# Three 16-head attentions in slots of two 32-row score units

## Chip, cores, metric

The kernel runs on one core of one Trainium2 chip. The metric is the device time of one execution in microseconds; less is better. Of three runs of the kernel before, the median is 2901.11 us (2893.4 to 2903.73). Units are us unless marked ns.

## What is computed

A decoder of four layers over x (32 batches x 128 positions x 128 features, f32). Each layer has a self-attention, a cross-attention and a feed-forward part, each behind a layer norm and with a residual add. The change touches three of these twelve stages, all attentions with 16 heads of 8 features:

```
L0a  self attention of layer 0: causal mask, scale 8^-0.5, output product WO
L0x  cross attention of layer 0: mask by (query, key), biases on q, k, v and the output, output product w_o
L2x  cross attention of layer 2: mask by key, biases on q, k, v, no output product

per batch and head:  scores = q_h k_h^T * scale + mask   (128 x 128)
                     out    = softmax(scores) v_h        (128 x 8)
x = x + concat(out) W_o
```

## The kernel before

All engines run the twelve stages in program order, each with its own hand-written sequence; semaphores join them. `x` stays in SBUF through the whole kernel. `attention16` (line 432) is the function of the three stages, and of a fourth, L3a, which the change doesn't touch.

**Groups, batches, units.** A stage works through NG = 8 groups of G = 4 batches. A group has 16 *units*: one unit is one batch and one *quad* of four heads, so 128 queries x 4 heads x 128 keys, which is one PSUM bank of 512 f32. Features 32j to 32j+31 belong to quad j. `all_groups` (L405) calls `units` per group; the body of group g also finishes group g-1 and prepares g+1.

**Path of a unit.** GpSimd (POOL) writes `kmask`, the batch's keys four times side by side, each copy zeroed but for the 8 feature rows of one head (L589). TensorE (PE) writes the mask bias into bank `S_BANK[j]` as a bf16 product with the identity (L615) and adds q times kmask, over 128 rows (L617). VectorE (DVE) takes the negated row maximum of the four heads (L793; in L0x L785, and L787 against a floor). ScalarE (ACT) takes four exponentials, each with its row sum (L746). PE transposes the four tiles (L625) into one of two banks, DVE copies them to `probsT` (L800). Once per batch PE forms the four quads' values in one bank by 16 products, each in its own 32 columns of the array (L642), and DVE forms the reciprocals of the row sums (L806, L808).

**Order.** In unit step u, PE issues the scores of unit u, then the transposes of unit u-3 (LAG = 3), and every fourth step the values. A score may enter its bank when the exponentials of unit u-4 are done. Between units each engine does its part of the group's other work, all of it through the one shared bank `M_BANK`: divisors (L680, copied by ACT at L754) and output product (L687) of group g-1, then of group g+1 the transposed layer norm (L387), q (L653), k (L659), v (L664), and in L0x the product of masked values (L672). DVE's parts are the copies of q and k (L837, L839) and v (L855, L858), the division (L864), the bias of the output (L868), the residual add (L875), statistics (L395) and the norm (L380).

**L0x only.** Fully masked rows need a term of their own: per batch DVE multiplies masked values by `e` (L816) and adds to the row sums (L819); PE adds the first to the output bank (L637).

## Time and profile before

| what | value |
|---|---|
| median of three runs | 2901.11 |
| the profiled execution: own time | 2893.23 |
| its span, first to last instruction | 2891.4 |
| mean granted TensorE clock | 0.912 |
| PE busy | 2320.5 (80%) |
| DVE busy | 2080.1 (72%) |
| ACT busy | 1579.9 (55%) |
| POOL busy | 1065.2 (37%) |
| score products L617 of L0a, L0x, L2x, busy | 131.2, 132.4, 130.7 |
| row maxima of L0a, L2x (L793), L0x (L785), busy | 88.0, 87.9, 87.3 |
| keys by mask on POOL (L589), L0a, L0x, L2x, busy | 129.3, 130.5, 129.4 |

How to read it: times are of one profiled execution. A matmul's own duration includes the way through the array, so the next one starts before it ends; what a stream costs is read from start to start. Clock 1.00 is the upper of the two levels (2.4 GHz), 0.50 the lower (1.2 GHz). L0a lasts from 27 to 310 us, L0x from 315 to 655, L2x from 1763 to 2040.

### The profile page before, as it was taken

Reading aid. Unit: us, or ns where it says so; the run is one execution under the profiler, and the core shown is the slowest. Engines: PE = TensorE matmul, PEld = TensorE weight load, DVE = VectorE, ACT = ScalarE, POOL = GpSimd, SP = SyncE. Lnnn points to the kernel's source line nnn. Section 1 sums busy time; section 2 is a strip of 40 time slices with the busy share of each in tenths; the row PEclk is TensorE's granted clock in tenths of the full one; section 3 lists DMA queues with packets and bytes.
Section 4 is the critical chain, followed back from the end, with each engine's and each line's share of the span. In section 5 each row is a group of like instructions: output and inputs, shape, how many; then the busy total and the mean of one; then the engine's idle time right before and its main releaser. Section 6 shows DMA issues by size and latency. Waiting matters only on the chain. (4 is left out here: it accounts for less than half of the span.)

```text
span 2891.4 us, 59552 instructions
## 1 busy us (share of the span) xinstructions
PE 2320.5 (80%) x16940; PEld 1530.6 (53%) x16940; DVE 2080.1 (72%) x6348; ACT 1579.9 (55%) x6701; POOL 1065.2 (37%) x1274
## 2 busy tenths in 40 slices
PE   5999798998998975267705888999868888799845
PEld 3666455556775654257703444666435554466633
DVE  6777799897886767612435766888778888566677
ACT  4777566663333432023305997777447777555557
POOL 4544455430000000773666665554245554000022
PEclk9999899999999976589957999999889999899977
DMA  6400000000000002188920000000000000000000
GB/s 207 157 1 1 23 23 23 22 1 1 1 1 1 1 30 89 52 251 270 287 60 13 1 1 23 16 15 8 1 1 2 2 1 1 22 16 15 8 7 23
DMA packets 94216, 121.14 MB, mean 42 GB/s; under 512 B 15696, under 2 KB 52112, under 8 KB 93712
## 3 DMA queue, kind: packets, MB, share of 16 engines
q1 hardware_dynamic: 76560, 84.87, 9.2%
q0 software_dynamic: 8192, 16.79, 2.0%
q10 hardware_dynamic: 9216, 16.78, 1.6%
q8 instruction: 81, 1.33, 0.2%
q14 instruction: 167, 1.37, 0.2%
HBM read 74.35 MB, written 44.04 MB: 41 GB/s over the span
## 5 line engine op out<-in xcount | busy, mean ns | idle before, releaser
L746 ACT ACTIVATE L0x_probs<-bank,L0x_nmax 128x128 f32<-128x128 f32 x512 | 181.2, 370 | 115.7 <-DVE L0x_nmax L787 115.6
L746 ACT ACTIVATE L3a_probs<-L3a_scored,L3a_nmax 128x128 f32<-128x128 f32 x512 | 198.9, 390 | 77.1 <-POOL L3a_nmax L571 75.7
L746 ACT ACTIVATE L0a_probs<-bank,L0a_nmax 128x128 f32<-128x128 f32 x512 | 181.1, 371 | 75.7 <-DVE L0a_nmax L793 72.2
L746 ACT ACTIVATE L2x_probs<-bank,L2x_nmax 128x128 f32<-128x128 f32 x512 | 181.1, 371 | 69.7 <-DVE L2x_nmax L793 69.0
L2152 ACT ACTIVATE L2a_probs<-bank,L2a_nmax 128x128 f32<-128x128 f32 x512 | 180.0, 424 | 24.2 <-DVE L2a_nmax L2195 20.2
L589 POOL TENSOR_TENSOR L0x_kmask<-L0x_kT,L0x_scaled_mask 128x512 f32<-128x512 f32 x128 | 130.5, 1043 | 147.8 <-DVE L0x_kT L837 110.5
L589 POOL TENSOR_TENSOR L0a_kmask<-L0a_kT,L0a_scaled_mask 128x512 f32<-128x512 f32 x128 | 129.3, 1040 | 132.2 <-DVE L0a_kT L839 100.2
L589 POOL TENSOR_TENSOR L2x_kmask<-L2x_kT,L2x_scaled_mask 128x512 f32<-128x512 f32 x128 | 129.4, 1042 | 110.7 <-DVE L2x_kT L837 94.2
L1402 POOL DMA_INDIRECT L1f_got<-slot_y,L1f_rows x128 | 122.0, 953 | 94.9 <-DMA slot_y<-L1f_y 55.6
L2069 POOL TENSOR_TENSOR L2a_vmask<-L2a_v,L2a_temperature 128x512 f32<-128x512 f32 x128 | 130.9, 1045 | 70.7 <-PE bank L2086 63.9
L617 PE MATMUL bank<-L3a_kmask,L3a_qT 128*128 128x512 f32 x256 | 137.8, 620 | 19.6 <-POOL L3a_kmask L589 18.8
L1392 POOL DMA_INDIRECT slot_x<-L1f_xn_all,L1f_rows x128 | 123.4, 964 | 78.3 <-DVE L1f_rows L1607 39.6
L1614 DVE COPY L1f_y<-bank 128x512 f32<-128x512 f32 x64 | 43.8, 689 | 146.8 <-PE bank L1480 143.7
L2458 ACT ACTIVATE L3x_probs<-bank,L3x_nmax 128x128 f32<-128x128 f32 x256 | 91.4, 385 | 104.7 <-DVE L3x_nmax L2501 104.7
L1091 ACT ACTIVATE L0f_relu<-bank 128x512 f32<-128x512 f32 x128 | 75.7, 597 | 120.7 <-PE bank L1045 120.1
L1054 PEld LDWEIGHTS bank<-w_L_ffn_W,L0f_h 128*128 128x128 f32 x1024 | 124.1, 192 | 29.7 <-issue 29.7
L589 POOL TENSOR_TENSOR L3a_kmask<-L3a_kT,L3a_scaled_mask 128x512 f32<-128x512 f32 x128 | 133.0, 1040 | 8.3 <-DVE L3a_kT L839 8.2
L2152 ACT ACTIVATION_READ_ACCUMULATOR L2a_probs<-bank,L2a_nmax 128x1 f32 x512 | 134.0, 264 | 0.0
L617 PE MATMUL bank<-L0x_kmask,L0x_qT 128*128 128x512 f32 x256 | 132.4, 599 | 0.0
L617 PE MATMUL bank<-L0a_kmask,L0a_qT 128*128 128x512 f32 x256 | 131.2, 594 | 0.0
L617 PE MATMUL bank<-L2x_kmask,L2x_qT 128*128 128x512 f32 x256 | 130.7, 592 | 0.0
L793 DVE TENSOR_REDUCE L0a_nmax<-bank 128x4 f32<-128x512 f32 x128 | 88.0, 687 | 57.0 <-PE bank L617 56.4
(678 smaller groups left out, 6871.1 us busy)
## 6 DMA issues: line engine op xcount, KB each, us to landing
slot_x<-zeros SPq DMA_DIRECT2D x64, 256.0 KB, 3.4
L1f_x_in<-slot_x SPq DMA_DIRECT2D x64, 256.0 KB
L1f_w_in<-L_ffn_keys SPq DMA_DIRECT2D x256, 64.0 KB
slot_y<-L1f_y ACTq DMA_DIRECT2D x64, 256.0 KB
L1f_values_w<-L_ffn_values SPq DMA_DIRECT2D x8, 512.0 KB, 6.3
x_res<-x SPq DMA_DIRECT2D x4, 512.0 KB, 5.6
w_L_ffn_W<-L_ffn_W SPq DMA_DIRECT2D x2, 1024.0 KB, 8.7
L0x_ctxT<-ctx_T SPq DMA_DIRECT2D x8, 256.0 KB, 3.1
```

Of the source, the lines that this page charges most:

```text
L589: nc.gpsimd.tensor_tensor(kmask[:, b % 2, j].rearrange("p (c k) -> p c k", c=PER), kT[:, a, batch(b)].unsqueeze(1).to_broadcast([128, PER, ...
L617: mm(S_BANK[j][:], lhsT=qT[:, a, batch(b)], rhs=kmask[:, b % 2, j], start=not masked, stop=True).then_inc(s_psum.sem, 1)
L746: done = nc.scalar.activation(probs[:, u % 4, batch(c)], src[:, batch(c)], ACT.Exp, bias=nmax[:, b, h:h + 1], accum_out=rsum[:, b, h:h + 1])
L793: v.tensor_reduce(nmax[:, b, heads], src, axis=AX, op=ALU.max, negate=True).then_inc(max_ready.sem, 1)
L1054: last = mm(Y_BANK[e % 2][:, batch(b)], lhsT=h[:, (2 * e + half) % 8, batch(b)], rhs=w2[:, e, half, :], start=(half == 0), stop=(half == 1))
L1091: nc.scalar.activation(relu[:, n % 4, :], H_BANK[n % 4][:], ACT.Relu).then_inc(relu_ready.sem, 1)
L1392: nc.gpsimd.indirect_dma_start(xs[h][:, :], bass.IndirectOffsetOnAxis(ap=rows[:, b * K + i:b * K + i + 1].bitcast(U32), axis=0), xn[:, bat ...
L1402: nc.gpsimd.indirect_dma_start(got[:, b % G_RING, i, :], None, ys[h][:, :], bass.IndirectOffsetOnAxis(ap=rows[:, b * K + i:b * K + i + 1]. ...
L1614: v.tensor_copy(y[:, n % Y_RING, :], Y_BANK[n % 2][:]).then_inc(y_ready.sem, 1)
L2069: nc.gpsimd.tensor_tensor(vmask[:, b % 2, j].rearrange("p (c k) -> p c k", c=PER), vv[:, a, batch(b)].unsqueeze(1).to_broadcast([128, PER, ...
L2152: done = nc.scalar.activation(probs[:, b % 2, j, batch(c)], S_BANK[j][:, batch(c)], ACT.Exp, bias=nmax[:, b, h:h + 1], accum_out=rsum[:, b ...
L2458: done = nc.scalar.activation(probs[:, u % 4, batch(ch)], S_BANK[r][:, batch(ch)], ACT.Exp, bias=nmax[:, b, i:i + 1], accum_out=rsum[:, b, ...
```

## The change

The three stages call a new function, `paired_attention16`; L3a keeps `attention16`. What it does:

- **Slots.** The step is a slot k of two units, 2k and 2k+1, eight slots to a group. PE issues both biases, both scores, then the transposes of the two units of slot k-1, then at most one step through the shared bank, then in odd slots the values of a batch. DVE takes both maxima, then makes both copies of slot k-1.
- **Score products over 32 rows.** Quad j multiplies only rows 32j to 32j+31 of q and of the keys, at row position 32j of the array.
- **One key product per batch.** Each 32-row part of `scaled_mask` now holds the pattern of its own four heads, so one POOL product serves all four quads.
- **Masked terms of L0x on POOL**, as three instructions, two batches behind; the product of masked values moves to slot 0 of its own group.
- The running order of the shared bank is norm, k, q, v in slots 4 to 7 (it was norm, q, k, v). Six more `affine_select` stand in the stage's preparation.

The old function against the new one, cut to its core (`-` is `attention16`, `+` is `paired_attention16`):

```diff
-        kmask = t("kmask", [128, 2, QUADS, PER * S])
+        kmask = t("kmask", [128, 2, PER * S])
...
-        scaled_mask = t("scaled_mask", [128, H])
+        scaled_mask = t("scaled_mask", [128, PER])
...
-            then(nc.gpsimd.affine_select(out=scaled_mask[:], in_=scaled_mask[:], compare_op=ALU.is_ge, fill=0.0, base=0,
-                                         pattern=[[-HD, H]], channel_multiplier=1))
...
+            for j in range(QUADS):
+                rows = scaled_mask[32 * j:32 * j + 32, :]
+                then(nc.gpsimd.affine_select(out=rows, in_=rows, compare_op=ALU.is_ge, fill=0.0, base=0,
+                                             pattern=[[-HD, PER]], channel_multiplier=1))
...
+        RUNNING_STEPS = (0, 2, 1, 3)
...
+                def masked_terms(g, a, b, first):
+                    if b == 0:
+                        pool.wait_ge(*z_ready.at(g, 1))
+                    if not (first and b == 0):
+                        pool.wait_ge(*av_psum.at(g, b))
+                    pool.wait_ge(*e_ready.at(g, b + 1))
+                    nc.gpsimd.tensor_tensor(ze[:, b, :].rearrange("p (h d) -> p h d", h=H),
+                                            z[:, a, batch(b)].rearrange("p (h d) -> p h d", h=H),
+                                            e[:, b, :].unsqueeze(2).to_broadcast([128, H, HD]), ALU.mult).then_inc(ze_ready.sem, 1)
+                    nc.gpsimd.tensor_tensor(extra[:], e[:, b, :], count[:, a, b:b + 1].to_broadcast([128, H]), ALU.mult)\
+                        .then_inc(extra_ready.sem, 1)
+                    pool.wait_ge(*extra_ready.at(g, b + 1))
+                    nc.gpsimd.tensor_tensor(rsum[:, b, :], rsum[:, b, :], extra[:], ALU.add).then_inc(sum_ready.sem, 1)
...
-                    for u in range(steps):
-                        b, j = u // 4, u % 4
...
-                        if not (first and u < 8):
-                            pool.wait_ge(*s_psum.at(g, u - 7))
...
-                        nc.gpsimd.tensor_tensor(kmask[:, b % 2, j].rearrange("p (c k) -> p c k", c=PER),
...
+                    for b in range(steps or 2):
+                        if steps:
...
+                            if not (first and b < 2):
+                                pool.wait_ge(*s_psum.at(g, 4 * b - 4))
+                            nc.gpsimd.tensor_tensor(kmask[:, b % 2].rearrange("p (c k) -> p c k", c=PER),
...
+                        if where_mask and not (first and b < 2):
+                            masked_terms(*before(g, a, b, 2, G), first)
...
-                def scores(g, a, u, first):
+                def scores(g, a, k, first):
+                    b, quads = k // 2, (2 * (k % 2), 2 * (k % 2) + 1)
+                    if k % 2 == 0:
+                        pe.wait_ge(*kmask_ready.at(g, b + 1))
...
-                    if not (first and u < 4):
-                        pe.wait_ge(*(decayed if decay else p_ready).at(g, u - 3))
+                    if not (first and k < 2):
+                        pe.wait_ge(*p_ready.at(g, 2 * k - 2))
...
-                        mm(S_BANK[j][:], lhsT=p.ident_bf[:], rhs=bias.unsqueeze(1).to_broadcast([128, PER, S]),
-                           start=True, stop=False)
-                    mm(S_BANK[j][:], lhsT=qT[:, a, batch(b)], rhs=kmask[:, b % 2, j],
-                       start=not masked, stop=True).then_inc(s_psum.sem, 1)
+                        for j in quads:
+                            mm(S_BANK[j][:], lhsT=p.ident_bf[:], rhs=bias.unsqueeze(1).to_broadcast([128, PER, S]),
+                               start=True, stop=False)
+                    for j in quads:
+                        part = slice(32 * j, 32 * j + 32)
+                        mm(S_BANK[j][:], lhsT=qT[part, a, batch(b)], rhs=kmask[part, b % 2, :], start=not masked, stop=True,
+                           tile_position=(32 * j, 0)).then_inc(s_psum.sem, 1)
...
+                    for k in range(steps or 4):
+                        if steps:
+                            scores(g, a, k, first)
+                        if k == 0 and where_mask and steps and not first:
+                            front(g, a, 4)
+                        if k == 3 and not first:
+                            outputs(g - 1)
+                        if (steps or k < 1) and not (first and k < 1):
+                            h, ha, hk = before(g, a, k, 1, PAIRS)
+                            transposes(h, ha, 2 * hk, first)
+                            transposes(h, ha, 2 * hk + 1, first)
...
+                            if k >= 4:
+                                front(g + 1, 1 - a, RUNNING_STEPS[k - 4])
+                        if k % 2 == 1 and not (first and k < 3) and (steps or k == 1):
+                            h, ha, hk = before(g, a, k, 3, PAIRS)
+                            values(h, ha, hk // 2, first)
...
-                def masked_terms(g, a, b):
...
-                    v.scalar_tensor_tensor(rsum[:, b, :], e[:, b, :], count[:, a, b:b + 1], rsum[:, b, :],
-                                           ALU.mult, ALU.add).then_inc(sum_ready.sem, 1)
...
+                            row_max(g, a, 2 * k, first)
+                            row_max(g, a, 2 * k + 1, first)
+                        if k == 2 and not first:
+                            divided(g - 1)
+                        if (steps or k < 1) and not (first and k < 1):
+                            h, ha, hk = before(g, a, k, 1, PAIRS)
+                            copy_out(h, ha, 2 * hk, first)
+                            copy_out(h, ha, 2 * hk + 1, first)
+                            if k % 2 == 0:
+                                reciprocals(h, hk // 2)
...
```

How the order of instructions moves, at two places. First PE in L0a, the last group, its first four units: before, `L615` is the bias, `L617` the score, `L625` four transposes, `L642` the values.

```order
L615 MATMUL bank<-L0a_score_bias,ident_bf 128x512
L617 MATMUL bank<-L0a_kmask,L0a_qT 128x512
L625 MATMUL bank<-ident,L0a_probs 128x128 x4
L615 MATMUL bank<-L0a_score_bias,ident_bf 128x512
L617 MATMUL bank<-L0a_kmask,L0a_qT 128x512
L625 MATMUL bank<-ident,L0a_probs 128x128 x4
L615 MATMUL bank<-L0a_score_bias,ident_bf 128x512
L617 MATMUL bank<-L0a_kmask,L0a_qT 128x512
L625 MATMUL bank<-ident,L0a_probs 128x128 x4
L615 MATMUL bank<-L0a_score_bias,ident_bf 128x512
L617 MATMUL bank<-L0a_kmask,L0a_qT 128x512
L625 MATMUL bank<-ident,L0a_probs 128x128 x4
```

The same four units with the change (`L1095` bias, `L1099` score over 32 rows, `L1107` transposes, `L1124` values, `L1164` divisors):

```order
L1095 MATMUL bank<-L0a_score_bias,ident_bf 128x512 x2
L1099 MATMUL bank<-L0a_kmask,L0a_qT 128x512 x2
L1107 MATMUL bank<-ident,L0a_probs 128x128 x8
L1095 MATMUL bank<-L0a_score_bias,ident_bf 128x512 x2
L1099 MATMUL bank<-L0a_kmask,L0a_qT 128x512 x2
L1107 MATMUL bank<-ident,L0a_probs 128x128 x8
L1124 MATMUL bank<-L0a_probsT,L0a_vpad 32x128 x16
L1164 MATMUL bank<-ident,L0a_rrep 128x128 x4
```

The two scores of a slot stand next to each other, and the transposes behind them are those of the slot just before, where they were those of three units before.

Second DVE in L0x, towards the end of a group, one unit step of the old order with its masked terms (`L816`, `L819`), copy and reciprocals:

```order
L785 TENSOR_REDUCE L0x_rowmax<-bank 128x4
L787 TENSOR_SCALAR L0x_nmax<-L0x_rowmax,L0x_nfloor 128x4
L816 TENSOR_TENSOR L0x_masked_v_scaled<-L0x_masked_v,L0x_e 128x128
L819 SCALAR_TENSOR_TENSOR L0x_rsum<-L0x_e,L0x_count,L0x_rsum 128x16
L800 COPY L0x_probsT<-bank 128x512
L806 RECIPROCAL L0x_rrec<-L0x_rsum 128x16
L808 COPY L0x_rrep<-L0x_rrec 128x128
```

One slot of the new order there:

```order
L1254 TENSOR_REDUCE L0x_rowmax<-bank 128x4
L1256 TENSOR_SCALAR L0x_nmax<-L0x_rowmax,L0x_nfloor 128x4
L1254 TENSOR_REDUCE L0x_rowmax<-bank 128x4
L1256 TENSOR_SCALAR L0x_nmax<-L0x_rowmax,L0x_nfloor 128x4
L1269 COPY L0x_probsT<-bank 128x512 x2
L1275 RECIPROCAL L0x_rrec<-L0x_rsum 128x16
L1277 COPY L0x_rrep<-L0x_rrec 128x128
```

The masked terms have left DVE for POOL, and two maxima with their floors now stand ahead of two copies.

## Rows read from the trace of the kernel before

**Rows 1.** Busy time per engine over six groups each: L0a, L0x, L2x.
```profile
core 0: us, PE busy (x) PEld busy (x) DVE busy (x) ACT busy (x) POOL busy (x), PEclk, DMA share, GB/s
63.91:266.66 202.75, 202.38 (x1609) 129.96 (x1608) 160.47 (x319) 149.90 (x781) 97.12 (x96) 1.00 0.19 71
358.10:602.86 244.76, 221.48 (x1707) 144.30 (x1705) 224.02 (x554) 155.33 (x811) 119.36 (x114) 0.99 0.06 20
1791.42:1996.14 204.72, 200.30 (x1585) 127.03 (x1584) 166.46 (x337) 149.58 (x781) 109.07 (x108) 1.00 0.05 16
```
**Rows 2.** Timeline, PE, one unit of L0a (start, us, instructions).
```profile
104.64 0.60 PE L625 MATMUL bank<-ident,L0a_probs 128*128 128x128 f32 x4
105.08 0.38 PE L615 MATMUL bank<-L0a_score_bias,ident_bf 128*128 128x512 bf16 x1
105.29 1.02 PE L617 MATMUL bank<-L0a_kmask,L0a_qT 128*128 128x512 f32 x2
106.15 0.60 PE L625 MATMUL bank<-ident,L0a_probs 128*128 128x128 f32 x4
```
**Rows 3.** Timeline, L3x: two biases, then 64-row products in pairs.
```profile
2531.61 0.59 PE L2358 MATMUL bank<-L3x_score_bias,ident_bf 128*128 128x512 bf16 x2
2532.14 1.16 PE L2363 MATMUL bank<-L3x_kT,L3x_qT 64*128 64x128 f32 x16
2533.23 1.98 PE L2341 MATMUL bank<-L3x_xnT,w_L_xattn_Wq 128*128 128x512 f32 x4
```
**Rows 4.** Timeline, L1a: 32-row products in pairs, and what follows.
```profile
952.28 0.71 PE L1697 MATMUL bank<-L1a_qk 32*128 32x128 f32 x8
952.92 1.05 PE L1745 MATMUL bank<-L1a_ones,L1a_sq 128*128 128x1 f32 x8
```
**Rows 5.** Timeline, L0a: DVE maximum and copy, then ACT's unit.
```profile
127.42 0.68 DVE L793 TENSOR_REDUCE L0a_nmax<-bank 128x4 f32<-128x512 f32 x1
128.02 0.68 DVE L800 COPY L0a_probsT<-bank 128x512 f32<-128x512 f32 x1
...
128.13 0.37 ACT L746 ACTIVATE L0a_probs<-bank,L0a_nmax 128x128 f32<-128x128 f32 x1 [0.70 <-DVE L0a_nmax L793]
...
128.49 0.36 ACT L746 ACTIVATE L0a_probs<-bank,L0a_nmax 128x128 f32<-128x128 f32 x1
...
129.43 0.21 ACT L746 ACTIVATION_READ_ACCUMULATOR L0a_probs<-bank,L0a_nmax 128x1 f32 x1
```
**Rows 6.** Groups by line, DVE, L0x, the same six groups but for 5 us.
```profile
L785 DVE TENSOR_REDUCE L0x_rowmax<-bank 128x4 f32<-128x512 f32 x94 | 64.1, 682 | 14.2 <-PE bank L617 13.5
L787 DVE TENSOR_SCALAR L0x_nmax<-L0x_rowmax,L0x_nfloor 128x4 f32<-128x4 f32 x95 | 31.0, 326 | 3.4
L816 DVE TENSOR_TENSOR L0x_masked_v_scaled<-L0x_masked_v,L0x_e 128x128 f32<-128x128 f32 x24 | 12.1, 502 | 0.0
L819 DVE SCALAR_TENSOR_TENSOR L0x_rsum<-L0x_e,L0x_count,L0x_rsum 128x16 f32<-128x16 f32 x24 | 10.1, 420 | 0.0
```
**Rows 7.** Tiles of L0x: ns min/median/max, first and last start.
```profile
L787 DVE TENSOR_SCALAR L0x_nmax<-L0x_rowmax,L0x_nfloor x128: 228/231/1084, 327.3 to 645.4; 128x4 f32<-128x4 f32 x128
L589 POOL TENSOR_TENSOR L0x_kmask<-L0x_kT,L0x_scaled_mask x128: 1031/1039/1158, 320.3 to 627.8; 128x512 f32<-128x512 f32 x128
```
**Rows 8.** Small POOL instructions: L3a by tile, L2f by line.
```profile
L571 POOL TENSOR_TENSOR L3a_nmax<-L3a_rowmax,L3a_minus x128: 201/202/203, 2163.8 to 2446.6; 128x4 f32<-128x4 f32 x128
L1244 POOL TENSOR_TENSOR L2f_sums<-L2f_halves 128x128 f32<-128x128 f32 x32 | 14.9, 464 | 2.5
```
**Rows 9.** Timeline: POOL's preparations and the DVE steps behind them.
```profile
2.80 0.92 POOL L114 TENSOR_SCALAR_AFFINE_SELECT table_quarter<-table_quarter 32x1 f32<-32x1 f32 x4
...
26.46 0.29 POOL L509 TENSOR_SCALAR_AFFINE_SELECT L0a_score_bias<-L0a_score_bias 128x128 bf16<-128x128 bf16 x1
...
27.28 1.11 DVE L380 TENSOR_SCALAR L0a_xn<-x_res,ln_scale,ln_shift 128x128 f32<-128x128 f32 x4
```
**Rows 10.** Windows: L1a but its ends, L3x but its ends, L1a's first 20 us.
```profile
925.00:1045.00 120.00, 115.51 (x1170) 73.06 (x1174) 92.11 (x295) 48.14 (x67) 0.00 (x0) 0.95 0.00 1
2500.00:2675.00 175.00, 164.63 (x1242) 111.22 (x1239) 117.90 (x306) 104.57 (x427) 0.00 (x0) 0.98 0.05 16
...
905.00:925.00 20.00, 16.73 (x79) 7.93 (x80) 8.90 (x26) 6.33 (x10) 0.00 (x0) 0.71 0.01 1
```

More of the change, by code:

```diff
@@ L2849 @@
 STAGES = [
-    lambda p: attention16(p, "L0a", "L0_attn_WQ", "L0_attn_WK", "L0_attn_WV", "L0_attn_WO", scale=HD ** -0.5, causal=True),
-    lambda p: attention16(p, "L0x", "L0_xattn_w_q", "L0_xattn_w_k", "L0_xattn_w_v", "L0_xattn_w_o", cross=True,
+    lambda p: paired_attention16(p, "L0a", "L0_attn_WQ", "L0_attn_WK", "L0_attn_WV", "L0_attn_WO", scale=HD ** -0.5, causal=True),
+    lambda p: paired_attention16(p, "L0x", "L0_xattn_w_q", "L0_xattn_w_k", "L0_xattn_w_v", "L0_xattn_w_o", cross=True,
                           b_q="L0_xattn_b_q", b_k="L0_xattn_b_k", b_v="L0_xattn_b_v", b_o="L0_xattn_b_o",
@@ L2858 @@
     lambda p: channel_attention(p, "L2a"),
-    lambda p: attention16(p, "L2x", "L2_xattn_Wq", "L2_xattn_Wk", "L2_xattn_Wv", cross=True, b_q="L2_xattn_bq",
+    lambda p: paired_attention16(p, "L2x", "L2_xattn_Wq", "L2_xattn_Wk", "L2_xattn_Wv", cross=True, b_q="L2_xattn_bq",
                           b_k="L2_xattn_bk", b_v="L2_xattn_bv", key_mask=True),
```

331 lines of the change are left out of this document (added).

## The prediction

> **What bounds the kernel now.** I read the page first: PE leads with 80% of the span, but the change touches three stages of twelve, so the share over the whole says little. The windows over six groups of each stage are the view that decides [rows 1]. POOL's count gives the groups: 96 key products are six groups of 16. A group of L0a lasts 202.75/6 = 33.8 us with PE busy 99.8% of it, DVE 79%, ACT 74%. L2x lasts 34.1, PE 98%. Both are bound by PE's issue. L0x lasts 40.8; there DVE is busy 37.3 a group and PE 36.9, so the two wait for each other, DVE a little more in demand.
>
> What a unit costs PE is read from start to start [rows 2]: transposes 0.44 (104.64 to 105.08), bias 0.21, score 0.86 (105.29 to 106.15), together 1.51, so 3.02 for two units.
>
> **PE's slot.** Two 32-row score products side by side are not in these stages, but two other stages hold the pattern. In L3x, 16 records of 64-row products (eight pairs of 128 columns) take 2532.14 to 2533.23 = 1.09 us [rows 3]. L617's two records of 512 columns take 0.86, so one record of 128 columns is 0.107; sixteen in a row would be 1.72, eight pair steps are 0.86. So the pairs do overlap, and 0.23 comes on top. In L1a eight 32-row records take 0.64 (952.28 to 952.92) [rows 4]: four pair steps are 0.43, and again 0.21 is on top. I take 0.20 for what stands on top inside the run (a weight load that can't be hidden at the start, and draining at the end), 0.10 for draining before it (bias to first product is 0.53 for two biases of 0.43 [rows 3]) and 0.10 for the exposed load of the first full-array instruction behind (L2341: four records at 0.43 would end after 1.88, they take 1.98 [rows 3]).
>
> A slot is then biases 0.43, drain 0.10, scores as a pair 0.86, 0.20, transposes 0.88, exposed load 0.10: **2.57 instead of 3.02**. That is 0.45 x 8 = 3.6 us of PE per group. The other PE work (values, projections, divisors, outputs) keeps its count and its form. PE's need becomes 33.8 - 3.6 = 30.2 in L0a, 30.5 in L2x and, from its busy time there, 36.9 - 3.6 = 33.3 in L0x. The pair at 512 columns is my extrapolation from 128; its ends are full overlap (0.86) and none (1.71), and I take 0.86, since both neighbours overlap fully.
>
> The Trainium skill, "TensorE: Matmul & The Clock Gate", Part 3, gives a pack of row tiles as one matmul's duration plus about 4 ns per further tile, with no price for going in and out. By that alone the slot would be 2.17 and PE's saving 6.8 a group; the rows above with their 0.4 of switching decide against it.
>
> **The chain inside a slot.** Slots shorten the distance: transposes follow one slot behind instead of three units. Laid out for L0a from the slot's start T: the scores' last record starts at T+1.06 and ends 0.59 later, T+1.65. Maximum one 0.69, maximum two 0.60 further on (DVE starts are 0.60 apart [rows 5]). ACT's unit takes 128.13 to 129.64 = 1.51, with 1.38 from unit to unit (four starts 0.34 apart) [rows 5]. So the first unit's exponentials are done at T+3.9, the second's at T+5.35. PE stands at the second set of transposes 2.12 after the start of slot k+1. After a bare slot of 2.57 that is T+4.69: PE waits **0.65**. After a slot with extra work (values 1.1, a projection 0.9) it waits nothing. Slot 0 of L0a and L2x is bare (0.65 in slot 1); slot 2 is bare too, but the outputs in slot 3 stand ahead of the transposes and cover it; slot 4 has only the norm's transposes, 0.2 is left in slot 5, where the key product also waits some 0.25 for ACT's copy of the norm. Sum of waits about 1.0. **Group of L0a 31.1, of L2x 31.4**: 2.7 each, 22 us per stage.
>
> **L0x.** DVE loses the masked terms, (12.1+10.1)/6 = 3.7 a group [rows 6]. It also loses collisions: the small L787 takes 231 ns at its median but up to 1084, about the 1039 of a POOL key product [rows 7], and 326 on average [rows 6]. POOL's key products fall from 16 to 4 a group, so I take the median: 16 x 0.095 = 1.5. DVE's need goes from 37.3 to 32.1, plus 0.6 between L785 and L787 (3.4/6). PE's is 33.3. The group before was 3.5 above its larger need, mostly DVE waiting for PE at the maximum; I keep half, 1.7, because PE now has both scores ready ahead of DVE's heavy slots 3 and 4, and get **35.0**: 5.8 x 8 = 46 us. The bounds are 33.3 (nothing lost) and 36.8 (all of it kept).
>
> **POOL** gets ze, extra and sum: 0.46 + 0.20 + 0.20 by the nearest instructions [rows 8], some 1.2 with the waits between, per batch. It gives up 12 x 1.04 per group, so it has room. Behind these three stand the mask conversions for the next group and the next key product, needed two slots later, and DVE's reciprocals wait for the sum: by the same laying out, with 0.93 for a maximum and its floor, `e` is ready 4.3 after DVE's slot begins, the sum at 5.5, and the reciprocals come at about 7: covered by 1.5. If that cover went, 1.5 a batch would be DVE time. SP's loads keep their wait. The k before q order puts k_ready two slots earlier; nothing waits for it now (PE's wait for the keys is already small), so it is worth nothing. The masked-value product in slot 0 makes L0x's bare slot a full one.
>
> **Preparation.** Six more affine selects at 0.23 [rows 9] with gaps 0.27: 1.6 us. In L0a POOL ended at 26.75, DVE started its norm at 27.28, so 1.1 comes through; in all three stages I take 3 (0 to 5).
>
> **Clock.** L0a and L2x ran at 1.00. L1a, with 32-row pairs, had 0.95 although PE was busy 96%; L3x, with 64-row pairs, 0.98 [rows 10]. I take 0.98 for the two PE-bound stages, 2% of 500 us = 10.
>
> **Sum:** 22 + 22 + 46 - 3 - 10 = 77. The profiled execution took 2893.23, so 2816 against it; it stood 8 below the median of the runs, and the forecast for a median is 2901 - 77 = **2824**.
>
> **Rivals.**
> - *The chain costs more.* Half the slots wait 0.65 on ACT instead of one: groups of 32.8 and 33.1, and L0x at 37. Gain 8+8+30 = 46, less 3: 2858. For it: ACT's two units take 2.76 of a slot, DVE's extras in slots 2 to 6 push maxima back. Against: PE's mean slot is 3.8. Chance 0.16.
> - *It costs nothing.* Needs alone, 30.2, 30.5, 33.3: 29+29+60-3 = 115, 2786. Chance 0.09.
> - *The clock falls* (ends slower). If the three stages got a mean clock c, PE needs (30.2+30.5+33.3)/c for three groups that took 108.7; from c = 0.86 down it is a loss. At 0.80 it is 117.5, 8 x 8.8 + 3 = 73 slower: 2974. For it: L1a's 0.95, and 0.71 in its first 20 us at PE 84% busy [rows 10]. Against: its middle, at 96%, never came near 0.86. The Trainium skill, same page, Part 4, says that the full clock doesn't engage for transpose-mode work; transposes go from 29% of a slot to 34%, and by that rule alone this rival would be likelier, but L0a with its 29% held 1.00. Chance 0.08, of it 0.05 slower.
> - *The pair doesn't overlap at 512 columns* (ends slower). Slot 3.42, 0.40 over now: 3.2 a group in L0a and L2x, about 1 in L0x: 59 + 3 slower, 2963. Against: rows 3 and 4 overlap. Chance 0.03.
>
> **Numbers.** The forecast's case has 0.64. Its own range, by the bounds of L0x (14 either way), the waits and the clock, is 2800 to 2850. The range to 2786 below and 2866 above takes in most of the first two rivals. A measurement of this kernel can tell about 0.5% (14.5 us) from no change. Faster by more: the forecast, nearly all of the first two rivals: 0.88. Within: 0.05. Slower: 0.07.
>
> **What would show it.** Right: the two score records of a slot starting within 0.01 of each other; slot starts 2.6 apart where nothing else stands; groups near 31 and 35; L0x's floor instruction near 231 ns on average; clock above 0.95. Wrong: score records one after the other; PE waiting for ACT's exponentials in most slots; DVE waiting for POOL's sum in L0x; a clock under 0.9 in any of the three stages.

## The result and the profile after

| | median | of the runs | ratio |
|---|---|---|---|
| before | 2898.34 | 2893.4 to 2903.73 | |
| with the change | 2824.35 | 2819.19 to 2831.36 | 0.9746, 95% interval 0.9717 to 0.9775 |

The forecast was 2824 in a range of 2786 to 2866. The kernel became 74 us faster. The profiled execution took 2819.19 (span 2817.5); over it PE is busy 2232.0 us (2320.5 before), DVE 2047.1 (2080.1), POOL 804.2 (1065.2), and the granted clock is 0.908.

The same view as [rows 1], windows over six groups of L0a, L0x and L2x:

```profile
core 0: us, PE busy (x) PEld busy (x) DVE busy (x) ACT busy (x) POOL busy (x), PEclk, DMA share, GB/s
57.90:244.60 186.70, 178.26 (x1640) 102.39 (x1632) 161.27 (x320) 145.37 (x784) 24.95 (x24) 1.00 0.24 91
330.80:548.00 217.20, 200.56 (x1710) 116.21 (x1707) 204.82 (x506) 150.43 (x812) 65.20 (x114) 0.98 0.07 23
1730.50:1918.90 188.40, 177.25 (x1616) 99.06 (x1608) 163.79 (x337) 145.24 (x782) 37.40 (x36) 1.00 0.06 18
```

| us a group | before | forecast | after |
|---|---|---|---|
| L0a | 33.8 | 31.1 | 186.70/6 = 31.1 |
| L0x | 40.8 | 35.0 | 217.20/6 = 36.2 |
| L2x | 34.1 | 31.4 | 188.40/6 = 31.4 |

POOL's 24 key products in six groups of L0a are one a batch (96 before). The clock was 1.00 in the two PE-bound stages. From stage start to stage start, L0a fell from 290.3 to 267.4, L0x from 343.6 to 306.2, L2x from 283.9 to 263.7: 22.9 + 37.4 + 20.2 = 80.5. The two spans differ by 73.9; the rest is scatter of stages that the change doesn't touch, L3a (308.7 and 312.4) and L1f (423.9 and 426.7) above all. A group of L3a took 36.5 in the profiles of before, e2, e4 and e7 and 37.1 or 37.2 in the others, so that difference isn't the change's.

PE's timeline in L0a answers to [rows 2] and [rows 4]. It shows the values that end slot 7, the bare slot 0, and slot 1 up to its second set of transposes, then the second set of slot 5. The last line is the first two score records of slot 0 by themselves.

```profile
220.68 1.08 PE L1124 MATMUL bank<-L0a_probsT,L0a_vpad 128*32 128x128 f32 x32
221.69 0.60 PE L1095 MATMUL bank<-L0a_score_bias,ident_bf 128*128 128x512 bf16 x2
222.23 1.13 PE L1099 MATMUL bank<-L0a_kmask,L0a_qT 32*128 32x512 f32 x4
223.29 1.10 PE L1107 MATMUL bank<-ident,L0a_probs 128*128 128x128 f32 x8
224.22 0.59 PE L1095 MATMUL bank<-L0a_score_bias,ident_bf 128*128 128x512 bf16 x2
224.75 1.13 PE L1099 MATMUL bank<-L0a_kmask,L0a_qT 32*128 32x512 f32 x4
225.82 0.66 PE L1107 MATMUL bank<-ident,L0a_probs 128*128 128x128 f32 x4
227.15 0.66 PE L1107 MATMUL bank<-ident,L0a_probs 128*128 128x128 f32 x4 [0.67 <-ACT L0a_probs L1228]
...
242.24 0.66 PE L1107 MATMUL bank<-ident,L0a_probs 128*128 128x128 f32 x4 [0.74 <-ACT L0a_probs L1228]
```
```profile
222.23 0.70 PE L1099 MATMUL bank<-L0a_kmask,L0a_qT 32*128 32x512 f32 x2
```

Read from start to start, the bare slot 0 is biases with the passage into the 32-row form 0.54 (221.69 to 222.23), the four score records 1.06, transposes 0.93: 2.53, against a forecast of 2.57. Four records of a 512-column product one after the other would need 4 x 0.43 = 1.72 (two need 0.86 in [rows 2]), and the first record of each score starts at 222.23, so the two scores do run side by side. In slot 1 PE then waits 0.67 for the exponentials of slot 0's second unit; forecast was 0.65. In slot 5 it waits 0.74, where 0.2 was forecast.

DVE in L0x, by line, over the same six groups, against [rows 6], and the tile of the floor instruction against [rows 7]:

```profile
L1254 DVE TENSOR_REDUCE L0x_rowmax<-bank 128x4 f32<-128x512 f32 x96 | 65.7, 684 | 6.9 <-PE bank L1099 5.9
L1256 DVE TENSOR_SCALAR L0x_nmax<-L0x_rowmax,L0x_nfloor 128x4 f32<-128x4 f32 x96 | 26.8, 279 | 3.4
L1277 DVE COPY L0x_rrep<-L0x_rrec 128x128 f32<-128x128 f32 x24 | 11.1, 462 | 0.8
L380 DVE TENSOR_SCALAR L0x_xn<-x_res,ln_scale,ln_shift 128x128 f32 x24 | 8.0, 393 | 0.0
```
```profile
L1256 DVE TENSOR_SCALAR L0x_nmax<-L0x_rowmax,L0x_nfloor x128: 229/229/1092, 305.5 to 585.7; 128x4 f32<-128x4 f32 x128
```

DVE's idle time before the maximum fell from 14.2 to 6.9, of which it waited for PE 13.5 and 5.9. The floor instruction is at 279 ns on average, not at its median of 229, and near 231 was one of the prediction's signs of being right: L0x's DVE still meets POOL. One such meeting, DVE's line and POOL's:

```profile
404.19 0.62 DVE L1256 TENSOR_SCALAR L0x_nmax<-L0x_rowmax,L0x_nfloor 128x4 f32<-128x4 f32 x1
403.74 1.04 POOL L1063 TENSOR_TENSOR L0x_kmask<-L0x_kT,L0x_scaled_mask 128x512 f32<-128x512 f32 x1 [9.49 <-DVE L0x_kT L1295]
```

The floor ends at 404.81, the key product at 404.78. Of the 96 floors of the six groups 16 are lengthened. Thirteen met a key product and end 0.02 to 0.04 after it; three met a mask conversion of 1.95 and end 1.3 before it does. Nine of the 24 `rrep` copies are lengthened, six by a key product and three by a mask conversion (`masked_k`), and end 0.08 or 0.09 after it. DVE is busy 204.82/6 = 34.1 a group, 94% of it. The waits over the same window (who waits for whom: total, times, longest) show that PE isn't free either:

```profile
ACT L0x_probs L1228 <- DVE L0x_nmax L1256: 66.0, 42, 2.0
POOL L0x_masked_v_scaled L1046 <- ACT L0x_e L1233: 66.0, 18, 4.7
...
PE bank L1107 <- ACT L0x_probs L1228: 14.5, 28, 0.7
```

### The profile page after: what moved, and what is told of

Same layout as the page of the kernel before. It is cut to its first block and busy times, and to the rows that moved or that the text cites. A ratio compares the mean times of both kernels' runs of the same rounds, so it can differ in the third digit from the quotient of the medians.

```text
span 2817.5 us, 58974 instructions
## 1 busy us (share of the span) xinstructions
PE 2232.0 (79%) x16936; PEld 1422.0 (50%) x16940; DVE 2047.1 (73%) x6284; ACT 1560.2 (55%) x6701; POOL 804.2 (29%) x1100
## 5 line engine op out<-in xcount | busy, mean ns | idle before, releaser
L617 PE MATMUL bank<-L3a_kmask,L3a_qT 128*128 128x512 f32 x256 | 137.9, 621 | 22.3 <-POOL L3a_kmask L589 22.1
L1851 POOL DMA_INDIRECT slot_x<-L1f_xn_all,L1f_rows x128 | 123.5, 964 | 79.1 <-DVE L1f_rows L2066 40.4
L1513 PEld LDWEIGHTS bank<-w_L_ffn_W,L0f_h 128*128 128x128 f32 x1024 | 124.1, 192 | 29.7 <-issue 29.4
L589 POOL TENSOR_TENSOR L3a_kmask<-L3a_kT,L3a_scaled_mask 128x512 f32<-128x512 f32 x128 | 133.0, 1040 | 8.4 <-DVE L3a_kT L839 8.4
L1976 ACT ACTIVATE L1f_xT<-bank 128x512 f32<-128x512 f32 x64 | 38.2, 597 | 163.7 <-PE bank L1923 153.7
L2545 PE MATMUL bank<-L2a_vmask,L2a_k 128*128 128x512 f32 x256 | 125.4, 612 | 2.6 <-ACT L2a_probs L2611 2.6
L779 DVE CUSTOM_DVE_ANT_0 L3a_scored<-bank,L3a_decay 128x128 f32<-128x128 f32 x512 | 117.5, 284 | 9.8 <-issue 9.5
L1513 PE MATMUL bank<-w_L_ffn_W,L0f_h 128*128 128x128 f32 x1024 | 124.3, 275 | 0.0
L1504 PE MATMUL bank<-L0f_xnT,w_L_ffn_W 128*128 128x512 f32 x256 | 122.8, 603 | 0.0
L1923 PE MATMUL bank<-ident,L1f_x_in 128*128 128x128 f32 x256 | 43.5, 295 | 87.6 <-DMA L1f_w_in<-L_ffn_keys 87.3
```

The lines of the kernel that those rows point to most:

```text
L589: nc.gpsimd.tensor_tensor(kmask[:, b % 2, j].rearrange("p (c k) -> p c k", c=PER), kT[:, a, batch(b)].unsqueeze(1).to_broadcast([128, PER, ...
L617: mm(S_BANK[j][:], lhsT=qT[:, a, batch(b)], rhs=kmask[:, b % 2, j], start=not masked, stop=True).then_inc(s_psum.sem, 1)
L779: done = v.tensor_tensor_reduce(out=scored[:, u % 4, batch(c)], in0=S_BANK[j][:, batch(c)], in1=decay_m[:], scale=1.0, scalar=-3e38, op0=A ...
L1504: mm(H_BANK[n % 4][:], lhsT=w1[:, e, 128 * half:128 * half + 128], rhs=xnT[:, a, :], start=True, stop=True)\
L1513: last = mm(Y_BANK[e % 2][:, batch(b)], lhsT=h[:, (2 * e + half) % 8, batch(b)], rhs=w2[:, e, half, :], start=(half == 0), stop=(half == 1))
L1851: nc.gpsimd.indirect_dma_start(xs[h][:, :], bass.IndirectOffsetOnAxis(ap=rows[:, b * K + i:b * K + i + 1].bitcast(U32), axis=0), xn[:, bat ...
```

## The experiments

Each is the changed kernel, or the one before, with one thing different. The first four shared a chip (before 2901.81, 2893.53 to 2906.55), the last four another (before 2901.63, 2897.17 to 2907.55). Groups are the mean of six from each profile. 

| run | median | ratio, 95% interval | L0a | L0x | L2x |
|---|---|---|---|---|---|
| e1_pairs_128 | 2879.13 | 0.9927 (0.9902 to 0.9952) | 33.2 | 41.2 | 33.0 |
| e2_units_32 | 3007.39 | 1.0370 (1.0340 to 1.0400) | 38.7 | 41.6 | 38.2 |
| e3_split | 2991.72 | 1.0309 (1.0262 to 1.0355) | 38.3 | 40.2 | 37.8 |
| e5_values_first | 2795.00 | 0.9640 (0.9614 to 0.9665) | 30.1 | 35.6 | 29.9 |
| e4_masked_dve | 2828.21 | 0.9752 (0.9733 to 0.9771) | 31.1 | 36.9 | 31.4 |
| e6_spare_keys | 2841.59 | 0.9779 (0.9751 to 0.9808) | 31.3 | 38.4 | 31.4 |
| e7_both | 2797.15 | 0.9635 (0.9616 to 0.9654) | 30.1 | 35.4 | 30.0 |
| e8_values_first_b | 2799.10 | 0.9646 (0.9623 to 0.9668) | 30.1 | 35.7 | 29.9 |

**e1_pairs_128: the slots and POOL's masked terms without the 32-row scores.** Scores run over 128 rows, and POOL makes four key products a batch again.

```diff
                     for j in quads:
-                        part = slice(32 * j, 32 * j + 32)
-                        mm(S_BANK[j][:], lhsT=qT[part, a, batch(b)], rhs=kmask[part, b % 2, :], start=not masked, stop=True,
-                           tile_position=(32 * j, 0)).then_inc(s_psum.sem, 1)
+                        mm(S_BANK[j][:], lhsT=qT[:, a, batch(b)], rhs=kmask[:, b % 2, j], start=not masked,
+                           stop=True).then_inc(s_psum.sem, 1)
```

> The changed kernel's slots and masked terms on POOL, but scores over all 128 rows with four zeroed key products per batch, as before the change. My sum (the gain of L0a and L2x is PE issue time that the 32-row pair saves): two units cost PE 3.02 again, groups of L0a and L2x go back to 33.8 and 34.1 (from 31.0 and 31.3), L0x, with only the masked terms off DVE and the POOL collisions back, to about 38.5 from 36.3; total about 2885. Rival (the order in slots or the lighter POOL makes the gain): groups stay near 31, total near 2825.

The order alone took 0.6 from a group of L0a and 1.1 from one of L2x. In L0x, order and masked terms on POOL together took nothing from a group (41.2 against 40.8; at a granted clock of 1.00 its groups took 40.5, and those of before 40.4 to 41.0). The kernel gained 23 us, more than the groups show: from stage start to stage start L0a, L0x and L2x took 282.4, 337.3 and 276.9, 21 us less, so a part was won in the first and last groups, which the six don't hold. The rest of the 74 comes with the 32-row scores and the single key product. L0x came out above its expectation of 38.5, for reasons that DVE's lines there (341 to 589 us) name:

```profile
L1253 DVE TENSOR_SCALAR L0x_nmax<-L0x_rowmax,L0x_nfloor 128x4 f32<-128x4 f32 x96 | 31.1, 324 | 3.4
L1257 DVE TENSOR_SCALAR L0x_eshift<-L0x_nmax 128x16 f32<-128x16 f32 x24 | 13.7, 572 | 0.8
L1272 DVE RECIPROCAL L0x_rrec<-L0x_rsum 128x16 f32<-128x16 f32 x24 | 5.9, 245 | 10.2 <-POOL L0x_rsum L1050 10.2
```

With four key products ahead of each masked sum the sum comes late, and the reciprocals wait 10.2 us in six groups, 1.7 a group. `eshift` is at 572 ns where it is at 175 in the change, another 1.6 a group. In the changed kernel the reciprocals don't wait: the cover that the prediction named holds there. It depends on where the key products stand, not only on their number, for e6 has as many as e1, three of the four behind the masked terms, and its reciprocals don't wait either.

**e2_units_32: the order of before, each unit's score over 32 rows, one key product a batch.** No score has a partner.

```diff
-                    mm(S_BANK[j][:], lhsT=qT[:, a, batch(b)], rhs=kmask[:, b % 2, j],
-                       start=not masked, stop=True).then_inc(s_psum.sem, 1)
+                    part = slice(32 * j, 32 * j + 32)
+                    mm(S_BANK[j][:], lhsT=qT[part, a, batch(b)], rhs=kmask[part, b % 2, :],
+                       start=not masked, stop=True, tile_position=(32 * j, 0)).then_inc(s_psum.sem, 1)
```

> The order of the kernel before, with its masked terms on DVE, but each unit's scores over 32 rows and one key product per batch. A 32-row product without a neighbour saves nothing and pays both switches of the array. My sum: a unit costs PE 0.21 + 0.10 + 0.86 + 0.20 + 0.44 + 0.10 = 1.91 against 1.51, so 6.4 more per group: L0a 40.2, L2x 40.5, L0x about 44; total about 3028, slower by 4 to 5%. Rival (the switches are cheap, the gain is the lighter POOL): total at or under 2898.

**e3_split: the changed kernel, but bias, score, bias, score** in a slot, so that the second bias parts the two scores.

```diff
-                        for j in quads:
+                    for j in quads:
+                        if masked:
                             mm(S_BANK[j][:], lhsT=p.ident_bf[:], rhs=bias.unsqueeze(1).to_broadcast([128, PER, S]),
                                start=True, stop=False)
-                    for j in quads:
                         part = slice(32 * j, 32 * j + 32)
```

> The changed kernel, but each slot issues bias, score, bias, score, so the two 32-row scores are no neighbours. My sum: no overlap (0.86 more) and one more passage into and out of 32-row form (0.40 more), 1.26 per slot, 10.1 per group, of which the 1.0 of waits on ACT is got back: L0a and L2x near 40.2, L0x near 44.5; total near 3035. If switching were free, 0.86 per slot alone: L0a and L2x near 37, L0x near 40; total near 2955. If the pair did not overlap in the changed kernel in the first place, nothing or only the switches: L0a near 33.

PE's timeline of the one and of the other, a unit and a slot of L0a:

```profile
164.75 0.38 PE L1103 MATMUL bank<-L0a_score_bias,ident_bf 128*128 128x512 bf16 x1
165.06 1.12 PE L1106 MATMUL bank<-L0a_kmask,L0a_qT 32*128 32x512 f32 x2
166.12 0.66 PE L1114 MATMUL bank<-ident,L0a_probs 128*128 128x128 f32 x4
166.61 0.38 PE L1103 MATMUL bank<-L0a_score_bias,ident_bf 128*128 128x512 bf16 x1
```
```profile
159.04 0.39 PE L1096 MATMUL bank<-L0a_score_bias,ident_bf 128*128 128x512 bf16 x1
159.36 1.12 PE L1099 MATMUL bank<-L0a_kmask,L0a_qT 32*128 32x512 f32 x2
160.41 0.39 PE L1096 MATMUL bank<-L0a_score_bias,ident_bf 128*128 128x512 bf16 x1
160.73 1.12 PE L1099 MATMUL bank<-L0a_kmask,L0a_qT 32*128 32x512 f32 x2
161.79 1.10 PE L1107 MATMUL bank<-ident,L0a_probs 128*128 128x128 f32 x8
162.72 0.38 PE L1096 MATMUL bank<-L0a_score_bias,ident_bf 128*128 128x512 bf16 x1
```

A *passage* is here what PE pays, beyond the columns that stream, for going from full-array work into 32-row work and back. A score alone over 32 rows takes 1.06 from its start to the transposes (165.06 to 166.12), and so did two side by side (222.23 to 223.29 above). The partner is free. A unit of e2 is 1.86 long against 1.51 in [rows 2], so one passage into the 32-row form and back costs 0.35; a slot of e3 is 3.68 against 0.43 + 1.72 + 0.88 = 3.03 without passages, 0.65 for two, 0.33 each; the slot of the change is 2.53 against 2.17, 0.36 for one. Three orders, one price. What makes the change pay in L0a is that a slot buys 0.86 of overlap for a single 0.36. Without the partner, 16 passages a group at 0.35 are 5.6, and e2's L0a is in fact 4.9 slower than before. Both kernels came out better than expected (3028 and 3035). In L0a a good half of that is the passage, which had been taken at 0.40: 16 x 0.05 = 0.8 of the 1.5 missing a group in e2, 16 x 0.07 = 1.1 of the 1.9 in e3. L0x missed by more (41.6 for 44, 40.2 for 44.5), because there PE took over as the bound and its idle time went: in e3 it is busy all of the 241.45 us of six groups, and at 246.72 of 249.74 in e2.

```profile
406.09:647.54 241.45, 241.45 (x1722) 129.81 (x1711) 207.68 (x506) 153.07 (x812) 66.11 (x114) 1.00 0.07 20
```

**e5_values_first: in odd slots the values of a batch stand ahead of the slot's transposes,** to cover the 0.67 in slot 1.

```diff
+                        if k % 2 == 1 and not (first and k < 3) and (steps or k == 1):
+                            h, ha, hk = before(g, a, k, 3, PAIRS)
+                            values(h, ha, hk // 2, first)
                         if (steps or k < 1) and not (first and k < 1):
...
-                        if k % 2 == 1 and not (first and k < 3) and (steps or k == 1):
-                            h, ha, hk = before(g, a, k, 3, PAIRS)
-                            values(h, ha, hk // 2, first)
```

> The changed kernel, but in odd slots the values of a batch stand ahead of the transposes instead of behind them. If PE's only losses in L0a and L2x are its waits for ACT's second unit behind a bare slot (slots 1 and 5, 0.65 and 0.2 to 0.5), the values fill them: L0a 30.1 to 30.3, L2x 30.3 to 30.6, 14 to 16 us less together; L0x is bound by DVE and stays within 0.5 a group; total near 2808. Rival (the wait only moves, since transposes and copies come 1.1 later in odd slots): within 5 us of 2824.

29 us faster than the change (0.9640 against 0.9746, each against the kernel before on its own chip) and beyond its expectation of 2808; its repeat on the second chip (e8) gave 2799.1. L0a and L2x came down by 1.0 and 1.5 a group, L2x below its expected 30.3 to 30.6. PE's waits for ACT over six groups fell from 8.4 to 1.6 us in L0a, where 3.1 of waits for DVE came in their place, and from 10.9 to 3.6 in L2x. From stage start to stage start the three stages took 3.5, 8.9 and 8.9 less than in the change. PE's timeline, slots 1, 2 and 5 of a group of L0a:

```profile
191.75 0.73 PE L1124 MATMUL bank<-L0a_probsT,L0a_vpad 128*32 128x128 f32 x20
192.41 1.09 PE L1107 MATMUL bank<-ident,L0a_probs 128*128 128x128 f32 x8
...
196.25 0.66 PE L1107 MATMUL bank<-ident,L0a_probs 128*128 128x128 f32 x4 [0.23 <-ACT L0a_probs L1228]
...
206.47 1.08 PE L1124 MATMUL bank<-L0a_probsT,L0a_vpad 128*32 128x128 f32 x32 [0.52 <-DVE L0a_probsT L1269]
```

The transposes of slot 1 no longer wait; 0.23 is left in slot 2, and in slot 5 the values now wait 0.52 for DVE's copies. L0x gained 0.6 a group, just beyond the 0.5 that was expected at most.

> The kernel of the earlier run with the values ahead of the transposes in odd slots, once more, as the reference on the same chip for the kernel that also moves the output bias: 2795 within 5.

**e4_masked_dve: L0x's masked terms back on DVE,** two instructions a batch, as in `masked_terms` of the kernel before.

```diff
-                        if where_mask and not (first and b < 2):
-                            masked_terms(*before(g, a, b, 2, G), first)
...
+                            if where_mask and k % 2 == 0:
+                                masked_terms(h, ha, hk // 2)
```

> The changed kernel with L0x's masked terms back on DVE (two instructions a batch), all else as in the change. Theory (L0x is DVE-bound after the change, 94% busy at 36.2 us a group): DVE gets back the 3.7 us a group that rows 6 showed and loses the collisions with POOL's ze, extra and sum; a group of L0x goes from 36.2 to 38 or 39, the kernel to about 2840 to 2848; L0a and L2x keep 31.0 and 31.3. Rival 1 (the collisions with POOL's masked terms cost DVE as much as the terms themselves): L0x stays within 0.5 of 36.2, the kernel at 2824 within 4. Rival 2 (PE's need bounds L0x, and DVE's 94% is slack that closes up): L0x rises by less than 1, the kernel below 2832.

The expectation of 38 to 39 for L0x missed. The group is 36.9, 0.65 longer, which is 5 us, and the two medians can't be told apart. Those are rival 2's numbers, but not its reason: DVE's busy share went from 94% to 97%, and e6 below shows that DVE's time does cost something here. Windows of L0x, six groups, then DVE's lines, then a stretch of its timeline:

```profile
327.20:548.30 221.10, 199.40 (x1709) 114.52 (x1708) 213.69 (x553) 150.64 (x812) 47.50 (x42) 1.00 0.07 22
```
```profile
L1239 DVE TENSOR_SCALAR L0x_nmax<-L0x_rowmax,L0x_nfloor 128x4 f32<-128x4 f32 x96 | 25.3, 264 | 3.4
L1260 DVE COPY L0x_rrep<-L0x_rrec 128x128 f32<-128x128 f32 x24 | 8.8, 368 | 0.8
L1268 DVE TENSOR_TENSOR L0x_masked_v_scaled<-L0x_masked_v,L0x_e 128x128 f32<-128x128 f32 x24 | 8.3, 344 | 0.0
L1271 DVE SCALAR_TENSOR_TENSOR L0x_rsum<-L0x_e,L0x_count,L0x_rsum 128x16 f32<-128x16 f32 x24 | 7.9, 328 | 0.0
```
```profile
440.83 0.29 DVE L1268 TENSOR_TENSOR L0x_masked_v_scaled<-L0x_masked_v,L0x_e 128x128 f32<-128x128 f32 x1
441.03 0.23 DVE L1271 SCALAR_TENSOR_TENSOR L0x_rsum<-L0x_e,L0x_count,L0x_rsum 128x16 f32<-128x16 f32 x1
441.17 1.28 DVE L1252 COPY L0x_probsT<-bank 128x512 f32<-128x512 f32 x2
```

Three things make the terms cheaper on DVE than [rows 6] said. Beside a POOL with few key products their means fall from 502 and 420 ns to 344 and 328. Their records overlap with their neighbours': from start to start the pair takes 441.17 - 440.83 = 0.34, where the two durations add up to 0.52. And other DVE instructions are shorter than in the change: the norm (L380), which there stood beside the masked terms, has 341 ns for 393, and `rrep` has 368 for 462. `rrep` had met key products and mask conversions, not the masked terms, so for it the move only shifted what stands beside it. DVE's busy time rises by (213.69 - 204.82)/6 = 1.5 a group, not by 3.7, and of the 1.5 less than half reaches the group.

**e6_spare_keys: three further key products a batch on POOL,** into a tile that nobody reads. The kernel's output doesn't depend on them.

```diff
+                        if steps:
+                            then = Chain(pool, spare_steps, g)
+                            then.n = 3 * b
+                            for _ in range(3):
+                                then(nc.gpsimd.tensor_tensor(kspare[:].rearrange("p (c k) -> p c k", c=PER),
+                                                        kT[:, a, batch(b)].unsqueeze(1).to_broadcast([128, PER, S]),
+                                                        scaled_mask[:].unsqueeze(2).to_broadcast([128, PER, S]), ALU.mult))
```

> The changed kernel with three more key products per batch on POOL, into a tile that nobody reads; they stand behind the masked terms, so POOL is as busy as before the change, 12.5 us a group more, while PE and DVE keep their instructions and order. Theory (POOL's products beside DVE lengthen DVE's instructions, which matters only where DVE bounds): L0a and L2x rise by at most 0.3 a group, L0x by 1.5 to 3 (the floor instruction's mean from 279 ns to 330 or more), together 15 to 28 us: about 2840 to 2850. Rival 1 (no collisions of weight, POOL's load is free in every stage): 2824 within 4, floor instruction within 10 ns of 279. Rival 2 (the fall in DVE's time is worth much in the PE-bound stages too, through later maxima and exponentials): L0a and L2x rise by 1 or more a group, over 2855.

The direction held: L0a and L2x rose by 0.2 and 0.0, L0x by 2.2 a group, and its stage from 306.2 to 323.0. It isn't certain that all of the 2.2 is POOL's: four of the six groups took 37.7, which is 1.5 more than the change's mean, and the other two 40.9 (at a granted clock of 0.92) and 39.0. The change's six took 35.4 to 36.7. The medians differ by 17 us, but one of the four runs took only 2827.58 and the two intervals overlap, so the cost is read from the profile alone. The same lines of DVE in L0x:

```profile
L1263 DVE TENSOR_REDUCE L0x_rowmax<-bank 128x4 f32<-128x512 f32 x96 | 65.4, 681 | 3.6 <-PE bank L1108 2.9
L1278 DVE COPY L0x_probsT<-bank 128x512 f32<-128x512 f32 x97 | 62.1, 680 | 0.0
L1265 DVE TENSOR_SCALAR L0x_nmax<-L0x_rowmax,L0x_nfloor 128x4 f32<-128x4 f32 x96 | 40.7, 424 | 3.4
L1286 DVE COPY L0x_rrep<-L0x_rrec 128x128 f32<-128x128 f32 x24 | 13.5, 563 | 0.8
L380 DVE TENSOR_SCALAR L0x_xn<-x_res,ln_scale,ln_shift 128x128 f32 x24 | 8.7, 423 | 0.0
```

With POOL busier, the floor goes from 279 to 424 ns and `rrep` from 462 to 563, while the maximum and the copy, which read PSUM, stay at 681 and 680. So POOL's key products cost DVE time in some of the instructions whose tensors lie in SBUF alone: the floor, `rrep` and the norm. The reciprocals (242 and 237) and the statistics (280 and 279) lie there too and didn't grow. It costs the kernel something only where DVE is near its limit: in L0a DVE's busy time rose as well, by 0.5 a group, and the group by 0.2. Between e1's L0x and the change's lie 5.0 a group; by this run 1.5 to 2.2 of them go to the key products. What the 32-row scores alone are worth in L0x wasn't run.

**e7_both: values first, and L0x's output bias added on POOL.**

```diff
+                def output_bias(g):
+                    for b in range(G):
+                        last = nc.gpsimd.tensor_tensor(rows_of_x(p, g, b), rows_of_x(p, g, b), w[b_o][:], ALU.add)
+                    last.then_inc(bias_added.sem, 1)
...
+                        if b == 0 and not first and b_o:
+                            output_bias(g - 1)
```

> The changed kernel with two edits: the values stand ahead of the transposes in the odd slots (as in the run that gave 2795), and the addition of the output bias to x in L0x is done on POOL, one batch behind the masked terms of slot 0, instead of on DVE. Theory (DVE bounds L0x): DVE gives up some 0.9 us a group, the group of L0x falls from 35.6 to about 34.8, the kernel to about 2789; L0a and L2x stay at 29.9. Rival 1 (the four additions on POOL collide with DVE's instructions, or POOL's masked sum comes later and DVE's reciprocals wait for it): L0x at 35.6 or above, 2795 to 2800.

DVE's busy time in six groups of L0x is 198.76, 204.65 without the move (e5), 1.0 less a group. The group is 35.4 against 35.6 and 35.7, 0.2 less, where 0.8 less was expected; the whole stage took 302.1 in this profile, which is of the slowest of the five executions, against 297.3 and 299.4. The medians 2797.15 and 2799.10 on the same chip can't be told apart, and they lie where rival 1 put them. As in e4, only a small part of what is taken from DVE arrives in the group. Of these two kernels e5 is the simpler one, and I keep it.

## Why the prediction was right, and where it was off

- **PE's slot.** 2.57 forecast, 2.53 measured, by the same parts: 0.53 and 0.54 into the scores, 1.06 and 1.06 for the scores, 0.98 and 0.93 for the transposes. Carrying the price over from the 128-column pairs of two other stages [rows 3, 4] to 512 columns was sound, since what stands on top of the overlap came out alike: 0.20 inside the run at 512 columns, 0.21 and 0.23 at 128. The rule that the prediction set against it (the Trainium skill, "TensorE: Matmul & The Clock Gate", Part 3) gives a slot of 2.17; the 0.36 that the trace adds to it is the passage.
- **The chain.** Laid out from the slot's start it gave the second unit's exponentials at 5.35 and 0.65 of wait in slot 1; the trace has them done at 5.40 (221.69 to 227.09) and 0.67 of wait. The terms that the prediction wrote down add up to 5.23 (1.65 + 0.69 + 1.51 + 1.38), and the trace has some 0.1 more between a maximum's end and ACT's start, so the 5.35 was better than its own sum. Slot 5 was mis-sized: 0.2 of wait (and 0.25 for a key product) forecast, 0.74 measured. So PE waits for ACT 8.4/6 = 1.4 a group in L0a and 10.9/6 = 1.8 in L2x, not 1.0, and it is busy 29.7 and 29.5, not 30.2 and 30.5. The two misses cancel, and L0a (31.1) and L2x (31.4) came out as forecast to the digit, which is partly luck. Rival 1, half of the slots waiting, is wrong for these two stages: two slots of eight wait in L0a, three in L2x. In L0x PE waits for ACT 28 times in six groups, in nearly five slots of eight, and there the group did come out above its forecast.
- **L0x.** 35.0 forecast, 36.2 measured, which is 1.2 x 8 = 10 us too much gain. The term that failed is DVE's need: forecast 32.1, measured 34.1. PE's was right (33.3 forecast; busy 33.4). The prediction's sum stood on the larger need, PE's 33.3; in fact DVE's is the larger, which is 0.8 of the 1.2, and 2.1 instead of 1.7 on top of it is the other 0.4. Of DVE's saving, 3.7 was for the masked terms and 1.5 for the floor's collisions. The floor gave (325 - 279) x 16 = 0.7 instead of 1.5, because POOL's key products and mask conversions still meet 16 of 96 floors (35 before), and those it meets are no shorter for it (0.42 to 0.71 us, 0.32 to 0.86 before). `rrep` at 462 ns and the norm at 393 stand above the 318 and 341 of before, by 4 x 0.14 + 4 x 0.05 = 0.8: the nine `rrep` that meet POOL last 0.62 to 1.11 us, where eleven lasted 0.36 to 0.44. These two are 1.6 of the 2.0. The last 0.4 is overlap: DVE's lines in the windows of before and after add up to 250.2 and 224.4 against busy times of 224.02 and 204.82, so 6.6 of overlap between lines went. Of it 3.9 is the copies, which now overlap each other (66.2 and 62.3 for as many), and the other 2.7, 0.45 a group, left with the masked terms: their 3.7 was durations, of which a part lay over their neighbours. The bounds given for L0x, 33.3 to 36.8, held it.
- **Half of the wait kept.** The 1.7 on top of the larger need came out as 36.2 - 34.1 = 2.1 with the 0.6 between instructions in it. What e4 and e7 add is that DVE doesn't bound L0x alone: 1.5 more of DVE gave 0.65, 1.0 less gave 0.2. PE is idle 36.2 - 33.4 = 2.8 a group there, 14.5/6 = 2.4 of it waiting for ACT, which waits for DVE's floor. I read this as a loop of DVE, PE and ACT in which each has slots that the others wait for; no run here isolates it.
- **POOL.** "It has room" was right, and the 1.5 of cover for the sum as well: no wait of DVE for it. e1 shows an order in which the cover goes.
- **Clock.** Forecast 0.98 in the two PE-bound stages, 10 us. Measured 1.00 in both, so the term was not there. The Trainium skill, same page, Part 4, says that the full clock doesn't engage for transpose-mode work. Carried over to a stream of mixed work, as the prediction tried for its third rival, this isn't borne out: transposes are 0.93 of a slot of 2.53 here, at a granted clock of 1.00.
- **Preparation.** The forecast of 1.1 for L0a: the first norm of L0a starts at 27.28 in [rows 9] and at 28.2 to 28.4 in the five profiles e4 to e8, 0.9 to 1.1 later; e1, which has the old preparation, starts it at 27.3. In the profiled run of the change it is 29.32, as everything there began 1.0 later. In L0x and L2x of the change DVE waits 0.3 each for POOL's last preparation, so all three stages together paid 1.6, where the sum had 3.

The total was closer than its parts, and that is luck. The forecast's 22 + 22 + 46 - 3 = 87 for the three stages came out as 80.5, because L0x gave 37.4; the 10 taken off for a clock that stayed at 1.00 made up for it; and the stages that the change doesn't touch took 6.6 more in the second profile than in the first.

Why a term moved from DVE to POOL brought so little could in part be read beforehand. In these traces the floor, `rrep`, the norm and `eshift` grow beside a POOL product (229 at the median, 1092 at most for the floor), and those that read PSUM don't (681 to 684 ns whatever POOL does). The Trainium skill, "SBUF — State Buffer", section "Who interferes with whom", says that the two engines share one pair of ports as an exclusive lock, and names copies and tensor-scalar instructions among those that can take it, and reductions as those that never do. The trace agrees with both, with the ends 0.02 to 0.09 us behind the key products' and with the maximum's 684; the floors that end 1.3 us before a mask conversion it doesn't explain. The Trainium skill, "Perfetto Trace Analysis", section "Optimizing Scalar/DVE Operations", adds that moving work between these two might not help, and that the profiled latency of an instruction's data access is about twice what it keeps the engine busy, because the write-acknowledgement half overlaps with the next instruction. e4 fits both: the move was worth 0.65 us a group, and the pair of terms takes 0.34 from start to start where its durations add up to 0.52.

## What to carry to other kernels

Price a row-tiled matmul by its passages, not by its products: here 0.33 to 0.36 us for each change from the full array to a 32-row tile and back, with one score inside or two, and a partner in another row tile rides free; so put the partners next to each other and keep full-array work from between them. Take DVE time from starts, not from durations, and don't count work moved from DVE to POOL at its durations: here 3.7 us of them a group were 1.5 of DVE's busy time and 0.65 of the group. Where a latency chain leaves a wait in a bare slot, look for an independent block already in the same slot that can stand ahead of the waiting one: here that was 29 us for an edit that only moves three lines.

## What the runs showed of the hardware that was not expected

- One score over 32 rows takes as long from start to start as two side by side, 1.06 us, and 0.20 more than one over 128 rows (0.86): the smaller contraction is not faster by itself, and slower once it is entered and left.
- A small DVE instruction that meets a POOL key product lasts until that one ends: the floors end 0.02 to 0.04 us after it, the `rrep` copies 0.08 or 0.09, and the floor's longest is 1092 ns, beside key products of 1040. Beside the conversion of the mask (1.95 us) three floors of 0.5 us end 1.3 before it.
- Fewer POOL products don't mean shorter DVE instructions everywhere: with 4 key products a group instead of 16 `rrep` went from 318 to 462 ns on average. What counts is how much of the POOL instruction is still to run when the DVE one arrives.
